# Routed experts with 71 slot tiles: other tile tables, 2 KB pieces for the sums, stores on ScalarE's queue

**Trace summary.** One profiled execution on the slowest core, in us unless ns is written; L12 is line 12 of the kernel. 1 busy time (PEld: TensorE's weight loads), 2 busy tenths in 40 slices (PEclk: granted clock), 3 DMA queues, 4 the chain that ended last, 5 costly groups with the idle time before them and its releaser, 6 DMA issues.

```text
span 2182.6 us, 53910 instructions
## 1 busy us (share of the span) xinstructions
PE 1856.9 (85%) x18888; PEld 1396.9 (64%) x18888; DVE 1667.2 (76%) x4757; ACT 1180.4 (54%) x2094; POOL 819.2 (38%) x863
## 2 busy tenths in 40 slices
PE   2899999999983999999169999999999649999990
PEld 1555555555543999999135555555555449999990
DVE  4578889898865777777646888888888767777772
ACT  1466666666632666666026666566666336666650
POOL 0002222322233666666500122222222446666554
PEclk9799999999975999999659999999999869999995
DMA  3000000000004676767500000000000056667658
GB/s 108 3 3 18 18 18 18 18 19 18 18 21 134 230 232 233 230 225 232 164 1 3 8 18 18 18 17 16 16 18 18 23 172 229 229 235 231 227 190 236
DMA packets 127732, 212.07 MB, mean 97 GB/s; under 512 B 16456, under 2 KB 97994, under 8 KB 127178
## 3 DMA queue, kind: packets, MB, share of 16 engines
q1 hardware_dynamic: 109898, 172.74, 24.8%
q0 software_dynamic: 17408, 35.95, 4.9%
q10 hardware_dynamic: 256, 1.07, 0.2%
HBM read 167.49 MB, written 42.24 MB: 96 GB/s over the span
## 4 chain that ended last, share of the span: by engine, by line
DVE 31%; issue 25%; PE 22%; POOL 17%; DMA 2%; ACT 1%; SPq 1%; POOLq 0%; DVEq 0%; ACTq 0%
DVE negmax L1005 12%; POOL y_by_token L591 11%; PE ps_scores L1388 5%; DVE negmax L1000 5%; POOL probs L586 4%; PE ps_scores L1379 4%; PE ps_scores L1424 3%; PE ps_scores L1432 2%; PE ps_scores L1392 2%; DVE negmax L1026 2%; DVE stats L1061 1%; POOL x_by_slot L548 1%; DMA w<-y_by_token 1%; PE ps_work L1351 1%; DVE rden L1035 1%
## 5 line engine op out<-in xcount | busy, mean ns | idle before, releaser
L667 ACT ACTIVATE probs<-ps_scores 128x1536 f32<-128x1536 f32 x256 | 371.2, 1450 | 61.8 <-PE ps_scores L1436 61.7
L591 POOL DMA_INDIRECT y_by_token<-probs,y_row x288 | 338.9, 1177 | 164.6 <-POOL probs L586 117.2
L631 ACT ACTIVATE gelu<-ps_scores,w 128x256 f32<-128x256 f32 x576 | 242.0, 471 | 246.3 <-PE ps_scores L1225 245.2
L884 DVE SCALAR_TENSOR_TENSOR probs<-ps_scores,w,gelu 128x256 f32<-128x256 f32 x576 | 252.4, 480 | 155.0 <-ACT gelu L631 154.8
L1223 PE MATMUL ps_scores<-moe_hi 128*128 128x256 f32 x1152 | 351.0, 305 | 4.0 <-DVE moe_lo L907 4.0
L548 POOL DMA_INDIRECT x_by_slot<-rows,slot_now x256 | 251.1, 981 | 252.6 <-DVE rows L1144 184.9
L1225 PE MATMUL ps_scores<-moe_hi,moe_lo 128*128 128x256 f32 x1152 | 326.7, 284 | 0.0
L1224 PE MATMUL ps_scores<-moe_lo,moe_hi 128*128 128x256 f32 x1152 | 326.5, 283 | 0.0
L1005 DVE TENSOR_REDUCE negmax<-ps_scores 128x4 f32<-128x1024 f32 x256 | 311.0, 1215 | 0.0
L1234 PE MATMUL ps_scores<-w,probs 128*128 128x128 f32 x2304 | 304.4, 275 | 2.0 <-DVE probs L884 2.0
L1000 DVE TENSOR_REDUCE negmax<-ps_scores 128x4 f32<-128x512 f32 x256 | 176.5, 690 | 164.4 <-PE ps_scores L1432 163.6
(11 more groups left out here) (213 smaller groups left out, 4414.5 us busy)
## 6 DMA issues: line engine op xcount, KB each, us to landing
w<-in_experts SPq DMA_DIRECT2D x144, 836.0 KB, 4.3
x_slots<-x_by_slot SPq DMA_DIRECT2D x144, 130.0 KB, 4.3
w<-y_by_token SPq DMA_DIRECT2D x64, 256.0 KB, 4.0
y_by_token<-probs,y_row POOLq DMA_INDIRECT x288, 3.1
qk_stack<-negmaxT SPq DMA_DIRECT2D x256, 8.0 KB
x_by_slot<-rows,slot_now POOLq DMA_INDIRECT x256, 2.4
out<-x SPq DMA_DIRECT2D x4, 1024.0 KB, 9.2
x_by_slot<-in_no_rows ACTq DMA_DIRECT2D x8, 130.0 KB, 3.8
```

What stands on the lines that cost most here:

```text
L591: pool.indirect_dma_start(out=y_by_token, in_=y[:, par, s_, :], in_offset=None, out_offset=bass.IndirectOffsetOnAxis(ap=y_row[:, par, s_:s ...
L631: last = nc.scalar.activation(gelu[:, c, :], ps_gate(c), ACT.Gelu, bias=w[:, par, B_GATE + c:B_GATE + c + 1])
L667: nc.scalar.activation(probs[:, u % 2, :], scores, ACT.Exp).then_inc(a.exp, 1)
L884: last = nc.vector.scalar_tensor_tensor(hid[:, par % 2, c, :], ps_up(c), w[:, par, B_UP + c:B_UP + c + 1], gelu[:, c, :], ALU.add, ALU.mult)
```

**Starting point.**

| what | value |
| --- | --- |
| time, median of 3 (lowest, highest) | 2183.78 us (2182.62, 2190.3) |
| profiled execution: time, span | 2184.42 us, 2182.6 us |
| busy: TensorE, VectorE, ScalarE, GpSimd | 85%, 76%, 54%, 38% |
| stretch 700 to 1056 us (experts f): TensorE, VectorE, GpSimd busy | 346.38, 268.11, 213.43 us |
| stretch 1056 to 1096 us (sums of f): TensorE, VectorE, GpSimd busy | 0, 32.09, 21.68 us |
| first fetch of the sums issued, f and g | 1053.18 us, 2135.26 us |
| transfers of the sums, each stage | 32 of 256 KB |
| stores of the output | 4 of 1024 KB, issued from 2165.46 us |

**Computes.**

```python
x = x + attention_a(layernorm(x))   # 16 heads, causal
x = x + ffn(layernorm(x))           # routed experts
x = x + attention_b(layernorm(x))   # 16 heads, window of 128
x = x + ffn(layernorm(x))           # the same experts

def ffn(x):                         # E = 8 experts, F = 512, top 2
    probs = softmax(x @ router_w.T)
    token_probs, idx = top_k(probs, 2)
    gates = sum(token_probs[..., None] * one_hot(idx, 8), axis=-2)
    for each expert w1, b1, w2, b2, wg, bg, with its column g of gates:
        h = gelu(x @ wg.T + bg) * (x @ w1.T + b1)
        out = out + (h @ w2.T + b2) * g[..., None]
    return out
```

**Patch.** The slot tiles are 71 for 72 (64 full ones and at most 7 more), so the loops run 17 rings of four and three tiles written out. The tile table is built with steps between the experts' shifts where a second comparison stood, and the tiles that every input has in use are released (`routed` 2) ahead of the handling of the spare ones (`routed` 3). The first weights are requested ahead of the wait for the pads. A chunk of 512 tokens is laid out so that a partition holds four tokens that follow each other in `y_by_token`; GpSimd makes the matching token numbers (`token_rows`), which were an input before. The loops of the sums are written out. The output is stored in eight parts, issued by ScalarE. The parts left out below put the 17 rings and the three last tiles into the loops of TensorE, VectorE and ScalarE in the same way, and declare the tables.

```diff
@@ -185,7 +185,10 @@
         sb, sem = m.sb, m.sem
         NB, NT = m.batches, m.tiles
 
-        SLOT_TILES = -(-(NT * P * TOP // SLOTS + E) // RING) * RING
+        SLOT_TILES = NT * P * TOP // SLOTS + E - 1
+        TABLE = -(-(NT * P * TOP // SLOTS + E) // RING) * RING
+        RINGS = SLOT_TILES // RING
+        REST = SLOT_TILES - RINGS * RING
         TOKENS = NT * P
         FULL = TOP * TOKENS // SLOTS
         REGION = TOKENS + SLOTS
...
@@ -360,11 +364,11 @@
             return atts[t].stats if t in atts else moes[t].routed
 
         VAR_STEPS = 4
-        DONE = {"a": 3, "b": 3, "f": 3, "g": 3}
+        DONE = {"a": 3, "b": 3, "f": 4, "g": 4}
 
         x_dram = ins["x"].rearrange("b (j p) d -> p (b j) d", p=P)
         out_dram = out.rearrange("b (j p) d -> p (b j) d", p=P)
-        STORES = 4
+        STORES = 8
 
         def ps_gate(c):
 
...
@@ -414,10 +418,10 @@
             def route_constants():
                 sp.wait_ge(s_const, 16 * 3)
                 for name, tile in (("router", router), ("before", before_f), ("earlier", earlier),
-                                   ("regions", regions), ("token_rows", token_rows),
+                                   ("regions", regions),
                                    ("count_steps", count_steps), ("tile_iota", tile_iota),
                                    ("expert_iota", expert_iota)):
-                    dst = tile[:].rearrange("p a b -> p (a b)") if name in ("earlier", "token_rows") else tile[:]
+                    dst = tile[:].rearrange("p a b -> p (a b)") if name == "earlier" else tile[:]
                     sp.dma_start(dst, ins[name]).then_inc(s_const, 16)
 
             def load_weights(t):
...
@@ -451,22 +455,36 @@
             def moe(t, following):
                 e = moes[t]
                 pad(sp, e, range(0, E, 2))
+
+                def load_w(i, par):
+                    expert = sp.value_load(tile_expert[0:1, bass.ds(i, 1)], min_val=0, max_val=E - 1)
+                    sp.dma_start(w[:, par, :], ins["experts"][bass.ds(expert, 1)].rearrange("a p c -> (a p) c")
+                                 ).then_inc(e.loaded[par], 16)
+
+                def load_slots(i, par):
+                    row = sp.value_load(tile_row[0:1, bass.ds(i, 1)], min_val=0, max_val=E * REGION - SLOTS)
+                    sp.dma_start(x_slots[:, par], x_by_slot[bass.ds(row, SLOTS)].rearrange("(s p) d -> p s d", p=P)
+                                 ).then_inc(e.loaded[par], 16)
                 sp.wait_ge(e.routed, 2)
+                load_w(0, 0)
                 sp.wait_ge(e.padded, 16 * E)
                 for par in range(2):
                     sp.wait_ge(e.scattered[par], 16 * TOP * QT * (NB // 2))
+                load_slots(0, 0)
+                for par in range(1, RING):
+                    load_w(par, par)
+                    load_slots(par, par)
+                sp.wait_ge(e.routed, 3)
 
                 def load(i, par):
-                    expert = sp.value_load(tile_expert[0:1, bass.ds(i, 1)], min_val=0, max_val=E - 1)
-                    row = sp.value_load(tile_row[0:1, bass.ds(i, 1)], min_val=0, max_val=E * REGION - SLOTS)
                     sp.wait_ge(e.y, i + 1)
-                    sp.dma_start(w[:, par, :], ins["experts"][bass.ds(expert, 1)].rearrange("a p c -> (a p) c")
-                                 ).then_inc(e.loaded[par], 16)
-                    sp.dma_start(x_slots[:, par], x_by_slot[bass.ds(row, SLOTS)].rearrange("(s p) d -> p s d", p=P)
-                                 ).then_inc(e.loaded[par], 16)
-                with sp.Fori(0, SLOT_TILES // RING) as m_:
+                    load_w(i, par)
+                    load_slots(i, par)
+                with sp.Fori(1, RINGS) as m_:
                     for par in range(RING):
                         load(RING * m_ + par, par)
+                for par in range(REST):
+                    load(RING * RINGS + par, par)
 
                 if following:
                     load_weights(following)
...
@@ -474,16 +492,17 @@
 
                 sp.wait_ge(e.y, SLOT_TILES + RING)
                 for par in range(RING):
-                    sp.wait_ge(e.stored[par], 16 * ST * (SLOT_TILES // RING))
-                y_tokens = y_by_token[0:TOP * TOKENS].rearrange("(c k j p) d -> c k p j d", c=TOP, j=CHUNK, p=P)
+                    sp.wait_ge(e.stored[par], 16 * ST * (RINGS + (par < REST)))
+                y_tokens = y_by_token[0:TOP * TOKENS].rearrange("(c k p j) d -> c k p (j d)", c=TOP, j=CHUNK, p=P)
 
                 def fetch(k, ring):
                     for c in range(TOP):
-                        sp.dma_start(y_in[:, ring, c], y_tokens[c, bass.ds(k, 1)].rearrange("a p j d -> (a p) j d")
+                        sp.dma_start(y_in[:, ring, c].rearrange("p j d -> p (j d)"),
+                                     y_tokens[c, bass.ds(k, 1)].rearrange("a p r -> (a p) r")
                                      ).then_inc(e.fetched[ring], 16)
                 for ring in range(CHUNKS):
                     fetch(ring, ring)
-                with sp.Fori(1, NT // CHUNK // CHUNKS) as i:
+                for i in range(1, NT // CHUNK // CHUNKS):
                     for ring in range(CHUNKS):
                         sp.wait_ge(e.x, CHUNKS * i - CHUNKS + ring + 1)
                         fetch(CHUNKS * i + ring, ring)
...
@@ -493,13 +512,6 @@
                     attention(t)
                 else:
                     moe(t, stages[k + 1] if k + 1 < len(stages) else None)
-            for c in range(STORES):
-                if stages[-1] in moes:
-                    sp.wait_ge(moes[stages[-1]].x, NT // CHUNK * (c + 1) // STORES)
-                else:
-                    sp.wait_ge(done(stages[-1]), DONE[stages[-1]])
-                part = tiles_of_part(c, STORES)
-                sp.dma_start(out_dram[:, part, :], x[:, part, :]).then_inc(s_out, 16)
             sp.wait_ge(s_out, 16 * STORES)
 
 
...
@@ -533,6 +545,9 @@
                                     compare_op=ALU.is_ge, fill=NEG, base=0, channel_multiplier=-1))
             step(pool.affine_select(out=window_kq[:, 1, :], in_=window_kq[:, 1, :], pattern=[[-1, P]],
                                     compare_op=ALU.is_gt, fill=NEG, base=0, channel_multiplier=1))
+
+            step(pool.iota(token_rows[:], pattern=[[CHUNK * P, NT // CHUNK], [1, CHUNK], [TOKENS, TOP]],
+                           base=0, channel_multiplier=CHUNK))
 
             def attention(t):
                 a, e = atts[t], follows.get(t)
...
@@ -592,16 +607,18 @@
                             out=y_by_token, in_=y[:, par, s_, :], in_offset=None,
                             out_offset=bass.IndirectOffsetOnAxis(ap=y_row[:, par, s_:s_ + 1], axis=0),
                         ).then_inc(e.stored[par], 16)
-                with pool.Fori(0, SLOT_TILES // RING) as m_:
+                with pool.Fori(0, RINGS) as m_:
                     for par in range(RING):
                         store(RING * m_ + par, par)
+                for par in range(REST):
+                    store(RING * RINGS + par, par)
 
                 def combine(i, ring):
 
                     pool.wait_ge(e.fetched[ring], 16 * TOP * (i + 1))
                     pool.tensor_tensor(y_in[:, ring, 0], y_in[:, ring, 0], y_in[:, ring, 1], ALU.add
                                        ).then_inc(e.scaled, 1)
-                with pool.Fori(0, NT // CHUNK // CHUNKS) as i:
+                for i in range(NT // CHUNK // CHUNKS):
                     for ring in range(CHUNKS):
                         combine(i, ring)
 
...
@@ -774,6 +790,13 @@
 
             for t in stages:
                 (attention if t in atts else moe)(t)
+            for c in range(STORES):
+                if stages[-1] in moes:
+                    act.wait_ge(moes[stages[-1]].x, NT // CHUNK * (c + 1) // STORES)
+                else:
+                    act.wait_ge(done(stages[-1]), DONE[stages[-1]])
+                part = tiles_of_part(c, STORES)
+                act.dma_start(out_dram[:, part, :], x[:, part, :]).then_inc(s_out, 16)
 
 
         @block.vector
...
@@ -798,8 +821,10 @@
             dve.wait_ge(s_dve_const, 2)
 
             def route_constants():
-                dve.wait_ge(s_const, 16 * 11)
+                dve.wait_ge(s_const, 16 * 10)
+                dve.wait_ge(s_setup, 12)
                 nc.vector.memset(ones_e[:], 1.0)
+                nc.vector.memset(shift_step[:], 0.0)
                 link(nc.vector.tensor_copy(before[:], before_f[:]))
 
             links = 0
...
@@ -844,18 +869,23 @@
 
                 over = lambda ap: ap.unsqueeze(1).to_broadcast([1, SLOT_TILES, E])
                 each = lambda ap: ap.unsqueeze(2).to_broadcast([1, SLOT_TILES, E])
-                link(nc.vector.tensor_tensor(tile_cmp[:], each(tile_iota[:]), over(tile_end[:]), ALU.is_ge))
+                link(nc.vector.tensor_tensor(tile_cmp[:], each(tile_iota[:, 0:SLOT_TILES]), over(tile_end[:]), ALU.is_ge))
```

(42 more changed lines are left out.)

**Forecast.** The prediction took TensorE, 97% busy, to bound the expert loop; savings of 9.7 + 6 + 5 + 8 = 28.7 us gave a forecast of 2155 us, range 2146 to 2166.

**Outcome.** New time over old: 0.9888, so faster.

The changed kernel took 2162.0 us (2159.59 to 2164.85, 4 runs) against 2185.66 us; the ratio is 0.9888, 95% interval 0.9868 to 0.9908. That is 24 us less, with an interval of about 20 to 29 us. The forecast was 2155 us.

What follows compares the result with a forecast made beforehand.

Steps and rivals of the forecast that it cites:

- all four terms: Savings on the path that sets the end: 9.7 us tiles, 6 us heads, 5 us sums of f, 8 us g.
- One tile less, 2 x 4.87 = 9.7 us: Expert stages: TensorE binds the loop, so a tile less in each of two stages takes away 9.7 us.
- the step that the loops keep their pace: Attention stages and tile loops: the bulk of the kernel keeps its pace, with slot tiles every 4.87 us.
- The head of an expert stage, 3 us each: Expert stage heads: spare tiles' table part moves behind the release, 2.5 us, plus some tenths; 6 us together.
- The sums of f, 5 us: Sums of f, 40.2 us: faster fetches save only gaps, about 4 us; loops written out about 1 more.
- the term for faster fetches: Sums of f: VectorE starts a chunk about every 2.0 us, so faster fetches save only the gaps, about 4 us.
- The reading that VectorE sets the pace: Sums of f: VectorE works without gaps at about 2.0 us a chunk, 16 chunks 31 to 32 us.
- Sums and stores of g, 8 us: End of g: fetches at 390 GB/s 21.5 us, stores 14.5, latency some 3; 39 us for 47.
- The price of 290 GB/s or less for 512-byte pieces: Sums and stores of g: 8.4 + 4.2 MB move at 290 GB/s or less in 512-byte pieces.
- The rival, in which the mixed stores slow the sums and every tile grows by 0.2 us: Sums and tiles: new pieces gain nothing, 142 tiles lengthen by 28 us, giving 2196 us; slower had chance 0.01.

**Why the prediction was right in direction and 7 us too low.**

The change made the kernel faster, 2162.0 us for 2185.66, and the time lies in the stated range of 2146 to 2166 us. The sum said 28.7 us; the timings say 24 us, and the stretches that the change touches, averaged over the runs in which a part was intact, say 20.8 us: tiles 6.7, heads 3.6, sums of f 3.0, sums and stores of g 7.5. The other 3 us lie within the interval of the timings and the scatter of the attention stages, whose code is the same (633.2 to 639.6 us and 662.3 to 672.5 us). Without them the time would be 2165 us, at the upper edge of the range, so it was partly luck that the time lies well inside: all four terms came out too large, g's the least, and nothing made up for them but this scatter. The two largest causes are the slot tile that is gone from each expert stage (6.7 us), and the output stores that run beside fetches in 2 KB pieces (45.38 to 39.97 us, 5.4 us). The loops of the sums written out gave 2.7 us in f and 2.0 us in g.

**One tile less, 2 x 4.87 = 9.7 us: the mechanism is right, 3.1 us of it were given back.** TensorE is the limit in the loop, and each tile costs its period: with 72 tiles in the changed kernel the two stages took 10.8 us longer. But the step that the loops keep their pace missed. The change put the two register loads of a tile behind SyncE's wait for a free buffer. The row transfer then left 1.18 us after the weights instead of 0.53 us, and where it took 6 us to land, ScalarE and after it the whole ring waited. The steps between tiles at the start of f were 6.72, 6.18 and 6.16 us once each, for 4.87. With the loads put back ahead of the wait the stages took 357.63 and 357.96 us, 9.75 us under before in all, and one step in 70 was over 5 us; with them behind it, the stages took 359.64 and 359.04 us on average, and each had two to seven such steps. This diff line was not priced at all.

**The head of an expert stage, 3 us each: the wrong wait was named.** The prediction held that nothing is loaded before the table is done and that 2.5 us of the table moved out of the way. In fact the head hangs on GpSimd's last scatter of rows. It starts 6.2 us behind the start of the table before (680.19 for 673.98 us) and 6.1 us after (675.89 for 669.78 us). In the kernel before SyncE's wait for it ended at 683.7 us, with the table out at 682.65 us: the table had 1.1 us of slack already, and about 0.5 us in g. In the changed kernel the table is out at 676.10 us and the wait for the scatter ends at 681.3 us, so the 2.4 us taken off the table bought nothing. What gained was the request for the weights ahead of that wait: put back behind it, the heads took 15.22 and 15.73 us, for 14.0 and 14.8 us on average with it ahead and 16.3 and 16.0 us before. The gain is held down by the scatter itself, which took 3.72 to 5.39 us to land in f and 4.86 to 5.69 us in g with the weights requested first, for 3.46 and 3.76 us without them. Of the 3.6 us saved in both stages 2.2 are this request, by one run, and 1.4 all other parts, which no run divides. The prediction named the early weights too, but left them at most some tenths of its 3 us.

**The sums of f, 5 us: 3.0 us, and the term for faster fetches was nothing.** The prediction gave 4 us to faster fetches and 1 us to the written-out loops. With 512-byte pieces the sums took 37.17 us, the same as with 2 KB pieces (37.23), and with the loops written out alone in the kernel before 37.50 us, for 40.23. So the larger pieces gave nothing, and the loops 2.7 us. With them written out the four statistics and the addition follow each other closely (14.0 us busy and 0.5 idle for 16.1 and 2.9); that this comes of the fixed addresses in VectorE's own loop is likely and not shown, as the loops of GpSimd and SyncE were written out with it. The reading that VectorE sets the pace was right, as it waits for GpSimd for 0.5 us in all behind its second addition; what it implies, that fetches do not matter, was not drawn to the end. VectorE's additions stretch from 0.67 to as much as 1.73 us while GpSimd adds: 17.7 us busy in the changed kernel for 14.2 before, which takes back much of what the statistics gain. In the changed kernel each of the 12 additions of VectorE that start within one of GpSimd's ends 0.54 to 0.56 us after it. The Trainium skill, SBUF — State Buffer, section "SBUF: two separate sides", says that VectorE operations with two SBUF inputs and GpSimd operations that read SBUF take turns on one port pair, each for its whole instruction; the stretched additions agree.

**Sums and stores of g, 8 us: 7.5 us, the size right, its parts only in part.** The block was priced by its bytes, 39 us; it took 39.97. The prediction gave all of it to the pieces and the stores. The loops written out alone took it from 47.34 to 45.38 us, which the prediction had in f only. With the stores behind the fetches the DMA engines wait for the ring of chunks, the fetches take 28 to 30 us whatever their pieces, and with 2 KB pieces and four stores the stretch took 46.02 us: large pieces alone bring nothing. With the stores beside the fetches and pieces of 512 bytes it took 43.43 us at 340 to 346 GB/s; with 2 KB pieces 39.97 us at 370 to 400 GB/s. So the early stores gave 2.0 us and the large pieces 3.5 us, those only once the stores were beside them. The price of 290 GB/s or less for 512-byte pieces was too low: the row of the kernel before that it was read from has slices of up to 346 GB/s itself. The Trainium skill, DMA: Bandwidth & Descriptors, section "Rules for kernel authors", says that spreading transfers over queues brings no bandwidth, as all run on the same 16 engines; in the runs here queue and order changed together, so they don't show what the queue alone does. What the traces show is the order: the stores no longer stand behind fetches that wait for buffers, and fill the gaps that were there.

The rival, in which the mixed stores slow the sums and every tile grows by 0.2 us, did not come. Tiles did grow, for a cause that the rival did not name, by 0.02 us each on average.

**What to carry to other kernels.**

A register load between a wait and the transfer that it releases adds to the latency of every refill; where, as here, the rows take 3.9 us of a period of 4.87 us to land, the loads belong ahead of the wait. Before a stage's setup is shortened, look for everything that the first transfer waits for: here the table was out 2.4 us earlier and a scatter on another engine set the time. Larger pieces pay where the DMA engines are the limit, so first put the transfers beside each other, then enlarge them.

**What the runs showed of the hardware that was not expected.**

- Writing out the loops of 16 short steps closed the gaps between VectorE's instructions within a step, not only those at the loop's end: four statistics took 0.87 us together for 0.98 us, and the idle time ahead of the statistics fell from 2.9 to 0.5 us in 64.
- A scatter of 128 rows took 3.46 us to land with no weights on the way, and 5.39 us when 836 KB of weights were requested 1.1 us after it; four other kernels with the early request had 3.72 to 4.25 us in the same place.
- An addition of VectorE that starts while GpSimd adds ends 0.55 us after GpSimd's, whenever it started: 0.69 us alone, up to 1.73 us so.
- The same attention code differed by up to 10.2 us between executions. The granted clock of TensorE from 50 to 110 us, 0.74 or 0.77 in two of them and 1.00 in six, does not order them: with 1.00 attention a took 633.20 to 639.56 us, with the lower ones 637.90 and 637.33 us.
